# Gate logits moved ahead of the recurrent keys' group products, and two key joins moved behind a layer norm

### What is the reference?

```
qkv = layer_norm(x) @ slow_W            # q, k, v, rk, rv, beta, rbeta for 8 heads
q, k = elu(q) + 1, elu(k) + 1           # divided by their sums
rk = softmax(rk)
z  = delta-rule scan over (q, k, v)     # first fast weights, 8 steps per group
h  = delta-rule scan over (z, rk, rv)   # second, recurrent fast weights
x  = x + h @ out_W
xf = layer_norm(x)
gate_logits = xf @ gate_w + gate_b
top2 = top_k(gate_logits, 2);  w = softmax(top2)
moe  = sum_k w_k * (relu(xf @ w1[e_k] + b1) @ w2[e_k] + b2)
out  = x + layer_norm(xf + moe)
```

### Which lines change?

On PE, `gate_logits` is split: the turning of `xf` and the logits' products come ahead of the products `rgram_of`, and the turning of the gate weights (`gates_turned`) stays behind them. On ACT, the copies `xf_taken` come ahead of the copies `rgram_taken`. The order of the bank fills follows. On DVE, `front(t + 2)` comes ahead of what is left of the key joins `elu`, where it came behind them. SP's order of transfers is as it was.

```diff
--- before.py
+++ after.py
@@ -91,8 +91,8 @@
 
 
 def ring_order(back, own, ahead):
-    return (BACK1 * back + RKT * own + KEYS1 * ahead + (RGRAM[0] + RGRAM[1]) * own + BACK2 * back + KEYS2 * ahead
-            + (AHEAD + OWN) * ahead)
+    return (BACK1 * back + RKT * own + KEYS1 * ahead + BACK2[:2] * back + (RGRAM[0] + RGRAM[1]) * own + BACK2[2:] * back
+            + KEYS2 * ahead + (AHEAD + OWN) * ahead)
 
 
 FULL = ring_order(True, True, True)
@@ -1082,7 +1082,7 @@
                     weave(gates(t - 1), summing, 1)
                     run(summing)
                     run(islice(keys, 2))
-                run(chain(init(t), keys, front(t + 2) if ahead else (), r_dot(t), r_delta(t)))
+                run(chain(init(t), front(t + 2) if ahead else (), keys, r_dot(t), r_delta(t)))
                 halves = rec(t, 0), rec(t, 1)
 
                 for _ in halves[0]:
@@ -1334,6 +1334,8 @@
                     mm = T_.matmul(vec_ps[:, q * GROUPS * E:(q + 1) * GROUPS * E], xT[:, q * P:(q + 1) * P], gate2[:],
                                    start=True, stop=True)
                 mm.then_inc(vec_full, 1)
+
+            def gates_turned(t):
                 done(pe, "gates", t + 1)
                 event(t + 1, "gT", 0, lambda ps: T_.transpose(ps[:, 0:P], g[:].rearrange("p e a q -> p (e a q)"), ident[:]))
 
@@ -1443,6 +1445,8 @@
                     o_turned(t + 1)
                     for p in range(2):
                         keys(t + 1, p)
+                if not first:
+                    gate_logits(t - 1)
                 for u in range(R_UNITS):
                     rgram_of(t, u)
                 if first:
@@ -1450,7 +1454,7 @@
                     for u in range(UNITS):
                         ffn_centre(u)
                 if not first:
-                    gate_logits(t - 1)
+                    gates_turned(t - 1)
                 if not last:
                     for p in range(2, 4):
                         keys(t + 1, p)
@@ -1477,6 +1481,7 @@
             iteration(NT - 1)
             h_turned(NT - 1)
             gate_logits(NT - 1)
+            gates_turned(NT - 1)
             experts(NT - 1)
             y_turned(NT - 1)
 
@@ -1672,10 +1677,11 @@
                     o_taken(t + 1)
                     for p in range(2):
                         keys_taken(t + 1, p)
+                if not first:
+                    xf_taken(t - 1)
                 for u in range(R_UNITS):
                     rgram_taken(t, u)
                 if not first:
-                    xf_taken(t - 1)
                     gates_taken(t - 1)
                 if not last:
                     for p in range(2, 4):
```

### Where does the old version spend its time?

How to read it: one execution, slowest core, us unless ns; L and a number is a source line. 1 busy time by engine, 2 the same in 40 slices (tenths; PEclk the granted TensorE clock), 3 DMA queues, 4 the chain that set the end, 5 groups by cost and what they waited for, 6 DMA issues and landing times.

```text
span 2600.3 us, 46394 instructions
## 1 busy us (share of the span) xinstructions
PE 1935.2 (74%) x18098; PEld 1214.0 (47%) x18098; DVE 2028.4 (78%) x4543; ACT 999.8 (38%) x2112; POOL 351.1 (14%) x261
## 2 busy tenths in 40 slices
PE   6855759688696959688796869687786969687765
PEld 4632644536272635536272635446362635445351
DVE  4749867879697978879797977778796978869681
ACT  3432234344343434344343334344343444343212
POOL 0000002030201102030202012030202112030303
PEclk9955779889796969789797969789796969798887
DMA  3000012020202111020202111020202111120202
GB/s 79 1 3 22 17 27 54 16 71 20 74 22 58 38 34 48 22 70 19 74 22 66 30 42 42 22 69 19 73 22 66 30 42 42 35 57 24 72 1 74
DMA packets 125387, 105.18 MB, mean 40 GB/s; under 512 B 59118, under 2 KB 92175, under 8 KB 124945
## 3 DMA queue, kind: packets, MB, share of 16 engines
q1 hardware_dynamic: 125170, 102.22, 15.5%
HBM read 84.31 MB, written 17.83 MB: 39 GB/s over the span
## 4 chain that ended last, share of the span: by engine, by line
PE 46%; DVE 27%; ACT 12%; DMA 6%; issue 4%; SPq 4%; POOL 2%; DVEq 0%; POOLq 0%; ACTq 0%
PE l_pair L1391 9%; PE h_ps L1344 9%; PE y_ps L1405 7%; DVE prod L935 5%; PE ring_ps L1185 5%; DVE qd L939 4%; DVE prod L954 3%; DMA gb<-g_rows 3%; SPq L473 3%; DVE zprod L915 2%; PE vec_ps L1317 2%; PE ring_ps L1217 2%; POOL gx L548 2%; DMA gram_rows<-exT 1%; PE h_ps L1291 1%
## 5 line engine op out<-in xcount | busy, mean ns | idle before, releaser
L548 POOL TENSOR_TENSOR gx<-xT,gb 128x512 f32<-128x512 f32 x256 | 350.3, 1371 | 2230.0 <-DMA gb<-g_rows 1692.1
L1391 PE MATMUL l_pair<-gx,w 64*128 64x512 f32 x1024 | 321.1, 702 | 94.2 <-POOL gx L548 51.6
L1651 ACT ACTIVATE hT<-l_pair 128x1024 f32<-128x1024 f32 x256 | 263.9, 1031 | 283.6 <-PE l_pair L1391 283.6
L1344 PE MATMUL h_ps<-prod,ident 128*128 128x128 f32 x2304 | 296.3, 284 | 74.2 <-DVE prod L954 74.2
L1344 PEld LDWEIGHTS h_ps<-prod,ident 128*128 128x128 f32 x2304 | 275.0, 196 | 96.9 <-DVE prod L954 89.6
L915 DVE TENSOR_TENSOR zprod<-dots,u 128x128 f32<-128x128 f32 (+7 forms) x256 | 186.1, 768 | 154.9 <-PE h_ps L1344 153.5
L1344 PE MATMUL h_ps<-zprod,ident 128*128 128x128 f32 x2304 | 293.4, 282 | 12.8 <-DVE zprod L915 11.5
L1344 PEld LDWEIGHTS h_ps<-zprod,ident 128*128 128x128 f32 x2304 | 269.2, 193 | 63.9 <-issue 43.8
L935 DVE TENSOR_TENSOR prod<-rk,eh 128x384 f32<-128x384 f32 (+6 forms) x224 | 268.3, 1239 | 31.8 <-ACT eh L1704 31.8
L1405 PE MATMUL y_ps<-hT,w 128*64 128x512 f32 x1024 | 289.4, 645 | 0.1
L1391 PEld LDWEIGHTS l_pair<-gx,w 64*128 64x128 f32 x1024 | 89.0, 203 | 257.4 <-issue 162.0
(11 more groups left out here) (214 smaller groups left out, 3133.5 us busy)
## 6 DMA issues: line engine op xcount, KB each, us to landing
gb<-g_rows SPq DMA_DIRECT2D x256, 256.0 KB, 4.1
raw<-gram_rows SPq DMA_DIRECT2D x128, 64.0 KB, 2.3
gram_rows<-exT SPq DMA_DIRECT2D x496, 16.0 KB, 1.8
out_h<-h_all SPq DMA_DIRECT2D x16, 256.0 KB, 2.8
rraw<-rgram_rows SPq DMA_DIRECT2D x112, 32.0 KB, 2.2
rgram_rows<-hs SPq DMA_DIRECT2D x128, 16.0 KB, 1.8
rgram_rows<-prod SPq DMA_DIRECT2D x128, 16.0 KB, 1.8
kqT<-in_dft SPq DMA_DIRECT2D x1, 1536.0 KB
```

The source lines that it names most:

```text
L548: pool.tensor_tensor(gx[e % 2][:], xT[:], gb[slot][:, e % CHUNK, :], ALU.mult).then_inc(gx_ready, 1)
L1344: mm = T_.matmul(h_ps[half][:, 0:HH * DH], ident[:], src[:, half * HH:(half + 1) * HH, j, :], start=(j == 0 and not last), stop=(j == m - ...
L1391: mm = T_.matmul(l1_ps[a], w1[rows, e, :], gx[e % 2][rows, :], start=True, stop=True)
L1651: S.activation(hT[e % 2][:], l1_pair[:], ACT.Relu).then_inc(hT_ready, 1)
```

### What were the times without the change?

| what | value |
|---|---|
| median of 3 runs | 2614.18 us (2613.58 to 2617.29) |
| the profiled execution: its time / its span | 2602.36 us / 2600.3 us |
| mean granted TensorE clock, share of full speed | 0.838 |
| DVE busy | 2028.4 us, 78% |
| PE busy | 1935.2 us, 74% |
| ACT busy | 999.8 us, 38% |
| POOL busy | 351.1 us, 14% |
| chain of waits, shares of the span | PE 46%, DVE 27%, ACT 12%, DMA 6%, SP's queue 4%, POOL 2% |

### Faster or slower?

New time over old: 1.0299, so slower.

| what | before | after |
|---|---|---|
| median | 2615.73 us (2613.58 to 2617.36, 4 runs) | 2693.36 us (2688.43 to 2699.78, 4 runs) |
| ratio, 95% interval | | 1.0299 (1.0273 to 1.0324) |
| profiled execution: its time / its span | 2602.36 / 2600.3 us | 2695.91 / 2693.8 us |
| DVE busy | 2028.4 us | 1963.9 us |
| PE busy | 1935.2 us | 1948.9 us |

The kernel is 77.6 us slower, by 3.0%; 2700 us, with 2676 to 2718, was forecast. The traced execution of before was quicker than the four timed ones of its table, so the two traces differ by 93.5 us.

What follows compares the result with a forecast made beforehand. DVE's later wait, for PE's expert slots, was taken to bound each round, through the gate weights' store behind SP's recurrent transfers; 15 rounds x 5.7 us = 86 us on 2614 us gave 2700 us, range 2676 to 2718 us.

Steps and rivals of the forecast that it cites:

- the later of VectorE's two waits: Before the recurrence, DVE idles 9.45 us for gate logits, later 6.77 us for PE's first sums; the second was claimed to count.
- the gates start 5.8 us earlier: On DVE, gates were to start at about 1235.4, 5.8 us earlier; some 3.5 us left after the exponential's wait on ACT.
- the group products move back by 6.2 us: On PE, the group products, started at 1229.22, were to follow the logits at about 1235.4, 6.2 us later.
- the store moves 0.5 us less: On SP's queue, 0.5 us of slack was taken off, so the gate weights' store was to leave 5.7 us later.
- all 15 rounds are alike, 5.7 us each: Each of fifteen rounds was to end 5.7 us later, with its store, experts and the recurrence's first sums.
- The sum of 86 us: Whole kernel: 15 rounds x 5.7 us = 86 us, added to 2614 us to give 2700 us.
- The strongest way to the other side: If rraw's reads did not hold the store, 3.5 us a round would reach the experts: 52 us less, 2562 us.
- TensorE's wait for the logits or its clock: Rival on PE: waiting for logits, then slots at lower clock; 2680 to 2700 us with store ahead of reads; no chance given.
- the recurrent products came too late for VectorE: Rival at DVE's `r_dot`: products arrive too late; 2700 to 2740 us with store ahead of reads; no chance given.
- the swap of two steps on VectorE alone: Rival on DVE: swapping `front` and the key joins bears part of the loss; 2630 us or more alone; no chance given.

### Why was the prediction right?

The main cause of the measured 77.6 us (ratio 1.0299, 1.0273 to 1.0324) is that the store of the gate weights stands on SyncE's queue behind the transfers of the recurrent products, and the change made these transfers start 6 us later in the round read (one round near the middle of each trace). With the store moved ahead of the reads on that queue, and all engines kept in the changed order, the kernel took 2611.5 us, the time of before (ratio 1.0011, 0.9995 to 1.0028).

Point by point:

- That the later of VectorE's two waits counts, the one for the expert slots on TensorE, held. The change cut the wait for the logits from 9.45 to 3.66 us in the round read, and the wait for the recurrence's first sums took all of it back, growing from 6.77 to 24.09 us.
- That the gates start 5.8 us earlier, and keep some 3.5 us of it because their exponential waits on ScalarE for the copies of the recurrent keys' group products, held: 5.8 us; a wait of 2.17 us for the exponential; gate weights done 3.9 us earlier, counted from the end of `back`, the layer norm ahead of the logits.
- That the group products move back by 6.2 us held: 6.0 us in the round read. That the store moves 0.5 us less, because it had that much slack behind the reads, was not so in this round: it still left 0.42 us behind the last read (0.47 before) and moved by the whole 6.0 us. In the other rounds of the changed kernel that have such reads it left 0.05 to 0.11 us behind them, so there the slack was used. Over the trace the mean distance of two stores grew from 145.50 to 150.86 us, so 5.4 us a round.
- That all 15 rounds are alike, 5.7 us each, was the step with the wrong size. In the last round no keys of a next tile are made, and the group products used to run far ahead of the logits: their writes began at 2388.90, 7.6 us ahead of the end of that layer norm (2400.21 - 3.67 = 2396.54), where in the round read they began 1.9 us behind it (1233.59 against 1231.73). With the change they begin 7.9 us behind it (2484.41 against 2480.21 - 3.67), 15.5 us later; some 3.6 us of this were slack, since in that round the gate weights had been the later of the two. The store moved by 12.1 us (store to store 140.67 us before, 152.73 us after). It is one round of 15, and the rest came out a little under 5.7. The last round's first writes and its logits, in the kernel before:

```profile
2388.90 5.54 SPq L489 DMA_DIRECT2D rgram_rows<-hs  x8
```

```profile
2400.21 0.29 DVE L987 COPY lg<-vec_ps 128x128 f32<-128x128 f32 x1 [3.67 <-PE vec_ps L1334]
```

- The sum of 86 us lies between the two measures. The spans of the two traces differ by 93.5 us: 13 x 5.36 = 69.7 us in the rounds between the first and the 14th store, 12.1 us in the last, 1.6 us behind it and 10.2 us up to the first store, of which 5.0 us were there at the first writes (220.83 against 225.82), ahead of anything that the change moves. That the traces' 15 rounds come so near to 86 us is in part luck: the first 14 make 69.7 + 10.2 - 5.0 = 74.9 us where 14 x 5.7 = 80 were reckoned, the last makes 12.1 instead of 5.7, and the two misses offset each other, 87.0 us in all. The medians differ by 77.6 us (by 83.0 us when the kernel before is taken at 2610.34 us, the median of 19 runs); how these divide over the rounds no timed run shows.
- The strongest way to the other side was that, where the reads do not hold the store, the gates' gain reaches the experts (52 us). It did not happen in the change. Its price came out, but its condition was too narrow: with the store freed of the reads alone, and still behind the 16 writes, the kernel took 2611.5 us, the time of before, and none of the gain came through. Only with the store between the two batches of writes, where nothing but the gate weights themselves held it, did the kernel take 2557.5 us beside 2610.3 us for the kernel before, 52.8 us less.

Three rivals were tested. If TensorE's wait for the logits or its clock were the cause, moving a transfer could not have given the time back; and the slots took 23.7 us from the first to the recurrence's sums against 23.8 us before. If the recurrent products came too late for VectorE, moving their reads later still would have cost more; it cost a wait of 1.76 us that idle time covered. And the swap of two steps on VectorE alone gave 2613.1 us, ratio 1.0013 (0.9997 to 1.0028), which leaves it 0.28% at most. From the other side, seven useless reads put ahead of the store in the kernel before made it 60.8 us slower, with every engine in the old order.

The store waited by its place alone: in the round read of the changed kernel the gate weights were copied by 1282.95 us and the store issued at 1292.85. The Trainium skill, in "DMA: Bandwidth & Descriptors", section "Anatomy of one DMA — SWDGE (gpsimd) path", states of transfers issued by GpSimd that any wait on a semaphore happens on the issuing sequencer before dispatch; these traces show the same on SyncE's queue, since SyncE, held by its issues and by its wait until the writes have landed, lets the store behind them pass only at the end. The same page of the Trainium skill, section "Issuing engines are not separate DMA queues", calls the sequencer's time to start a transfer usually small relative to the transfer. Here it is not: 23 issues took 5.77 + 4.96 + 4.39 = 15.1 us of the 16.9 us between the first write and the store, some 0.6 to 0.7 us each, while one of the 16 KB writes has landed 1.8 us after its issue (median).

### What carries over to other kernels?

A queue that issues transfers in program order is an engine like the others: when work is put forward on a compute engine, list what it pushes back, and follow that to the queue and to everything behind it there. Where two results reach a queue almost together (0.5 us apart here), making one earlier gains nothing until the queue's order is changed with it; with the store moved too, the same change was worth 2.1% instead of costing 3.0%. The store moved without the change was not run; in the round read of the kernel before it left 0.03 us behind the copy of the gate weights (1250.16 + 0.27 against 1250.46), so it had nothing to gain there. Rounds at the end of a loop, which lack part of the work, need a sum of their own.

### What did the runs show of the hardware?

VectorE's busy time fell by 64.5 us (2028.4 to 1963.9), with the same 4543 instructions. The instructions grew shorter where GpSimd was no longer at work beside them: VectorE's instructions that overlap one of GpSimd took 165.9 us more than instructions of the same line and shape that overlap none, and 102.4 us more in the changed kernel, which is 63.4 of the 64.5 us. One layer norm step on VectorE, and GpSimd's product at that moment, in the timelines of the kernel before:

```profile
1263.48 0.69 DVE L739 TENSOR_TENSOR sqr<-cen,scale_all 128x512 f32<-128x512 f32 x1
1264.21 1.79 DVE L745 TENSOR_TENSOR onorm<-sqr,scale_all 128x512 f32<-128x512 f32 x1
```

```profile
1264.19 1.27 POOL L548 TENSOR_TENSOR gx<-xT,gb 128x512 f32<-128x512 f32 x1 [1.91 <-PE l_pair L1391]
```

And the same step in the changed kernel, where GpSimd starts only at 1300.18 us:

```profile
1289.62 0.69 DVE L739 TENSOR_TENSOR sqr<-cen,scale_all 128x512 f32<-128x512 f32 x1
1290.35 0.69 DVE L745 TENSOR_TENSOR onorm<-sqr,scale_all 128x512 f32<-128x512 f32 x1
```

The step that began just behind GpSimd's product took 1.1 us longer than its neighbour of the same size, 1.79 against 0.69 us. The Trainium skill, "SBUF — State Buffer", section "SBUF: two separate sides", states that a VectorE instruction with two SBUF inputs and a GpSimd instruction that reads SBUF exclude each other on a shared pair of ports for a whole instruction; these rows agree. Here the shorter instructions were worth nothing, since VectorE then waited for TensorE.
